# Two attention stages of a one-core megakernel: scores two tiles ahead with three buffers, and linear attention by row and column groups of the PE array

## What was changed

In the expert block's attention the score and statistics buffers become three; PE makes the scores of tile t+2 ahead of the transposes of tile t, and DVE takes the reciprocal of tile t before the softmax of tile t+2.

In the linear attention, the gate's four groups leave the first projection: two run after the sum of squares, two inside the loop. The squares are summed by four column groups with a 32-column head mask. Keys and queries of one tile are multiplied in four row groups of 32 features (two heads each, even and odd), with two masked copies of the queries instead of eight per chunk. The values are applied with the value columns as the stationary side, one column group of 32 per two heads, and both the even and the odd result are made for every feature; ACT scales the odd one by its feature's parity, DVE adds the even one, and PE transposes the sum back to tokens on partitions. Normalization of keys and queries goes by halves of the tokens, so that the loop's first half is ready first.

```diff
@@ -1373,9 +1375,9 @@
...
-        f_S = [view(12 * K + 512 * j, 4, P) for j in range(2)]
+        f_S = [view(o, 4, P) for o in (12 * K, 12 * K + 512, 14 * K + 512)]
         f_pT = [view(13 * K + 512 * j, HALF) for j in range(2)]
-        f_st = [view(14 * K + 16 * j, 3, 4) for j in range(2)]
+        f_st = [view(14 * K + 16 * j, 3, 4) for j in range(3)]
...
@@ -1455,9 +1457,10 @@
 
             pe.wait_ge(*S.at("f_vev", 2))
             sc(0)
+            sc(1)
             for t in range(TT):
-                if t + 1 < TT:
-                    sc(t + 1)
+                if t + 2 < TT:
+                    sc(t + 2)
                 turn(t)
                 if t:
                     values(t - 1)
...
 
             soft(0)
+            soft(1)
             for t in range(TT):
-                if t + 1 < TT:
-                    soft(t + 1)
                 dve.wait_ge(*S.at("f_exp", 4 * t + 4))
-                nc.vector.reciprocal(f_st[t % 2][:, 2, :], f_st[t % 2][:, 1, :]).then_inc(S["f_rec"], 1)
+                nc.vector.reciprocal(f_st[t % 3][:, 2, :], f_st[t % 3][:, 1, :]).then_inc(S["f_rec"], 1)
+                if t + 2 < TT:
+                    soft(t + 2)
                 if t >= 1:
                     heads_out(dve, t - 1)
             heads_out(dve, TT - 1)
...
@@ -1925,14 +1928,19 @@
...
-        t_qm = [view(26 * K + 2048 * j, DC, HPC, P) for j in range(2)]
-        t_S = [view(30 * K + 2048 * j, XH, P) for j in range(2)]
+        t_qm = [view(26 * K + 2048 * j, DC, 2, P) for j in range(2)]
+        t_odd = [view(26 * K + 512 + 2048 * j, DC, P) for j in range(2)]
+        t_oc = [view(26 * K + 768 + 2048 * j, DC, P) for j in range(2)]
+        t_S = [view(30 * K + 2048 * j, 4, DC, 2 * P) for j in range(2)]
...
@@ -1949,63 +1957,96 @@
...
             dense_pe(pe, "tp", [(P, [(t_w[n][:, k, m * P:(m + 1) * P], half(U[1], k, h)) for k in range(DC)])
-                                for n in range(4) for m in range(DC) for h in range(NH)], "a" * 16, list(range(8)))
-
-            pe.wait_ge(*S.at("tp_ev_a", 16))
+                                for n in range(3) for m in range(DC) for h in range(NH)], "a" * 12, list(range(8)))
+            pe.wait_ge(*S.at("t_hm", 2))
             for n in range(4):
                 pe.wait_ge(*S.at("t_sq", n + 1))
-                for t in range(TT):
-                    o = (n // 2) * P + t * XH + (n % 2) * HPC
-                    mm = nc.tensor.matmul(ps[:, 4, o:o + HPC], t_sq[n // 2][:, n % 2, t * P:(t + 1) * P], hmask,
+                for h in range(NH):
+                    mm = nc.tensor.matmul(ps[32 * n:32 * n + 32, 4 + h, :], t_hmask, half(t_sq[n // 2], n % 2, h),
                                           start=True, stop=True)
             mm.then_inc(S["t_ss"], 1)
+            pe.wait_ge(*S.at("tp_ev_a", 12))
             pe.wait_ge(*S.at("t_root", 1))
+            for t in range(TT):
+                mm = nc.tensor.transpose(ps[:, 6 + t // 4, (t % 4) * P:(t % 4 + 1) * P], t_sd2[:, t * P:(t + 1) * P], ident)
+            mm.then_inc(S["t_rT"], 1)
+
+            def gate(g):
+                m, h = g // 2, g % 2
+                if g >= 2:
+                    pe.wait_ge(*S.at("tp_ev_a", 12 + g - 1))
+                for k in range(DC):
+                    mm = nc.tensor.matmul(ps[:, (2 if g < 2 else 6) + h, :], t_w[3][:, k, m * P:(m + 1) * P], half(U[1], k, h),
+                                          start=(k == 0), stop=(k == DC - 1))
+                mm.then_inc(S["tp_mm"], 1)
+
+            gate(0)
+            gate(1)
             pe.wait_ge(*S.at("t_silu", 6))
...
             for g in range(8):
-                n, c, h = g // 4, (g // 2) % 2, g % 2
+                h, n, c = g // 4, (g // 2) % 2, g % 2
+                pe.wait_ge(*S.at("t_rn", n + 1))
                 if g >= 4:
                     pe.wait_ge(*S.at("t_qk", g - 3))
                 for t in range(4 * h, 4 * h + 4):
-                    mm = nc.tensor.transpose(ps[:, g % 4, (t % 4) * P:(t % 4 + 1) * P],
+                    mm = nc.tensor.transpose(ps[:, 4 + g % 4, (t % 4) * P:(t % 4 + 1) * P],
                                              t_rep[:, n, t, c * P:(c + 1) * P], ident)
                 mm.then_inc(S["t_nrm"], 1)
             pe.wait_ge(*S.at("t_vev", 4))
...
+
+            def sc(t):
+                pe.wait_ge(*S.at("t_qm", t + 1))
+                for c in range(DC):
+                    for r in range(4):
+                        if t and c == 0 and r % 2 == 0:
+                            pe.wait_ge(*S.at("t_mask", 2 * (t - 1) + r // 2 + 1))
+                        rows = slice(32 * r, 32 * r + 32)
+                        mm = nc.tensor.matmul(ps[:, r, c * D:(c + 1) * D], t_x[1][rows, c, t * P:(t + 1) * P],
+                                              t_qm[t % 2][rows, c].rearrange("p i q -> p (i q)"), start=True, stop=True)
+                        if c == DC - 1:
+                            mm.then_inc(S["t_s"], 1)
+
+            def weigh(t):
+                if t >= 2:
+                    pe.wait_ge(*S.at("t_oev", t - 1))
+                pe.wait_ge(*S.at("t_mask", 2 * t + 2))
+                for c in range(DC):
+                    cols = slice(c * D, (c + 1) * D)
+                    nc.tensor.matmul(ps[:, 4 + t % 2, cols], t_W0[:, c, :],
+                                     t_x[0][:, c, t * P:(t + 1) * P].unsqueeze(1).broadcast_to([P, 2, P]),
+                                     start=True, stop=False, skip_group_check=True)
+                    for r in range(4):
+                        o = c * P + 32 * r
+                        mm = nc.tensor.matmul(ps[32 * r:32 * r + 32, 4 + t % 2, cols], t_v[:, t, o:o + 32],
+                                              t_S[t % 2][:, r, c, :], start=False, stop=True, skip_group_check=True)
+                mm.then_inc(S["t_om"], 1)
+
+            def by_token(t):
+                pe.wait_ge(*S.at("t_pick", t + 1))
+                for c in range(DC):
+                    mm = nc.tensor.transpose(ps[:, 4 + t % 2, c * P:(c + 1) * P], t_oc[t % 2][:, c, :], ident)
+                mm.then_inc(S["t_tok"], 1)
+
+            sc(0)
             pe.wait_ge(*S.at("t_qk", 8))
-
-            def sc(t):
-                for b in range(4):
-                    if t:
-                        pe.wait_ge(*S.at("t_mask", 4 * (t - 1) + b + 1))
-                    pe.wait_ge(*S.at("t_qm", 2 * t + b // 2 + 1))
-                    nc.tensor.matmul(ps[:, b, :], t_x[1][:, b // 2, t * P:(t + 1) * P],
-                                     t_qm[t % 2][:, b // 2, 4 * (b % 2):4 * (b % 2) + 4, :].rearrange("p h q -> p (h q)"),
-                                     start=True, stop=True).then_inc(S["t_s"], 1)
-
-            sc(0)
             for t in range(TT):
                 if t + 1 < TT:
                     sc(t + 1)
-                if t >= 2:
-                    pe.wait_ge(*S.at("t_oev", t - 1))
-                for c in range(DC):
-                    nc.tensor.matmul(ps[:, 4 + t % 2, c * P:(c + 1) * P], t_x[0][:, c, t * P:(t + 1) * P],
-                                     t_W0[:, c, :], start=True, stop=False, skip_group_check=True)
-                    for hd in range(HPC * c, HPC * (c + 1)):
-                        if hd % 4 == 0:
-                            pe.wait_ge(*S.at("t_mask", 4 * t + hd // 4 + 1))
-                        mm = nc.tensor.matmul(ps[:, 4 + t % 2, hd * DK:(hd + 1) * DK], t_S[t % 2][:, hd, :],
-                                              t_v[:, t, hd * DK:(hd + 1) * DK], start=False,
-                                              stop=True, skip_group_check=True)
-                mm.then_inc(S["t_om"], 1)
+                if 1 <= t < 3:
+                    gate(t + 1)
+                weigh(t)
+                if t:
+                    by_token(t - 1)
+            by_token(TT - 1)
+
...
         def t_act(act):
             norm_act(act, "tn", U[1], U[2], 0)
-            for g in range(16):
-                n, m, h = g // 4, (g // 2) % 2, g % 2
-                act.wait_ge(*S.at("tp_mm", g + 1))
-                dst = (t_raw + [t_g])[n]
-                nc.scalar.copy(half(dst, m, h), ps[:, g % 8, :]).then_inc(S["tp_ev_a"], 1)
+            def copies(lo, hi):
+                for g in range(lo, hi):
+                    n, m, h = g // 4, (g // 2) % 2, g % 2
+                    act.wait_ge(*S.at("tp_mm", g + 1))
+                    dst = (t_raw + [t_g])[n]
+                    bank = g % 8 if n < 3 else (2 if g < 14 else 6) + h
+                    nc.scalar.copy(half(dst, m, h), ps[:, bank, :]).then_inc(S["tp_ev_a"], 1)
...
-            for n in range(4):
-                silu(n)
+
+            def square(n):
                 act.wait_ge(*S.at("t_silu", n + 1))
                 nc.scalar.activation(t_sq[n // 2][:, n % 2, :], t_x[n // 2][:, n % 2, :],
                                      ACT.Square).then_inc(S["t_sq"], 1)
+            copies(0, 8)
+            silu(0)
+            square(0)
```

(144 more changed lines are left out.)

3 lines of the change are left out of this document (2 added, 1 removed).

## What the kernel has to compute

```python
# third stage (expert block), its attention; H = 4 heads of 64, one key and value head
scores = jnp.einsum('bhsd,btd->bhst', Q, Kc) * scale
attn = jax.nn.softmax(scores, axis=-1)
out = jnp.einsum('bhst,btd->bhsd', attn, Vc)
...
# fifth stage (linear attention); 16 heads of dk = 16
q = l2norm(jax.nn.silu(short_conv(hidden_states @ Wq.T, conv_q)).reshape(b, l, h, dk))
k = l2norm(jax.nn.silu(short_conv(hidden_states @ Wk.T, conv_k)).reshape(b, l, h, dk))
v = jax.nn.silu(short_conv(hidden_states @ Wv.T, conv_v)).reshape(b, l, h, dk)
def step(W, chunk):
    q_c, k_c, v_c = chunk
    inter = jnp.einsum('bqhk,bhkv->bqhv', q_c, W)
    qk = jnp.einsum('bqhd,bkhd->bhqk', q_c, k_c) * mask
    intra = jnp.einsum('bhqk,bkhv->bqhv', qk, v_c)
    W_new = W + jnp.einsum('bchk,bchv->bhkv', k_c, v_c)
    return (W_new, inter + intra)
...
o = (o - mu) * jax.lax.rsqrt(var + EPS_LN) * ln_gamma + ln_beta
gate = hidden_states @ Wg.T
return o * gate @ Wo.T
```

## The kernel as it stood

| | us |
|---|---|
| time, median of 3 runs (1893.93 to 1897.09) | 1894.87 |
| the profiled execution's own time | 1896.26 |
| its span in the profile | 1894.6 |
| mean granted PE clock of it, share of full speed | 0.899 |

### Profiler output for the unedited kernel

The page is one execution under the profiler, slowest core; times in us unless marked ns, Lnnn a source line. Parts: engine busy times, 40 slices in busy tenths (PEclk is TensorE's granted clock), DMA queues, the critical chain, the costliest instruction groups (busy, mean ns, idle before and its releaser), DMA issues.

```text
span 1894.6 us, 24102 instructions
## 1 busy us (share of the span) xinstructions
PE 1665.3 (88%) x8807; PEld 801.0 (42%) x8824; DVE 1054.9 (56%) x1548; ACT 752.7 (40%) x1191; POOL 750.1 (40%) x484
## 2 busy tenths in 40 slices
PE   7999987968999999999988669999705979899998
PEld 4777754422222222222235344444402467544443
DVE  2444452558999999999972333222377553522121
ACT  1444422466766767767751221111414231121121
POOL 0444432078998999989972010000000032000000
PEclk8999986979999999999987669999856879699999
DMA  2111101012000001000004100110180100100110
GB/s 69 39 34 39 39 12 53 0 58 67 8 13 19 20 14 30 7 19 25 13 7 175 67 0 17 34 35 32 34 182 10 33 1 1 45 23 22 45 44 22
DMA packets 37896, 66.64 MB, mean 35 GB/s; under 512 B 13765, under 2 KB 24409, under 8 KB 36261
## 3 DMA queue, kind: packets, MB, share of 16 engines
q1 hardware_dynamic: 34612, 64.47, 11.6%
q10 hardware_dynamic: 3200, 1.07, 0.2%
HBM read 56.33 MB, written 9.20 MB: 35 GB/s over the span
## 4 chain that ended last, share of the span: by engine, by line
PE 53%; POOL 22%; issue 11%; DVE 9%; DMA 2%; ACT 1%; SPq 1%; DVEq 0%; POOLq 0%; ACTq 0%
POOL arena L1258 20%; PE ps L1478 6%; PE ps L2214 6%; PE ps L2225 6%; PE ps L201 4%; PE ps L1491 3%; PE ps L350 3%; PE ps L341 3%; PE ps L224 3%; PE ps L363 2%; PE ps L1989 2%; PE ps L376 2%; PE ps L2005 2%; PE ps L217 1%; PE ps L387 1%
## 5 line engine op out<-in xcount | busy, mean ns | idle before, releaser
L1258 POOL TENSOR_TENSOR arena<-arena 128x768 f32<-128x768 f32 x248 | 532.6, 2189 | 19.3 <-DVE arena L1175 19.3
L878 PE MATMUL ps<-arena 32*128 32x512 f32 x1520 | 315.5, 649 | 0.7 <-ACT arena L1063 0.7
L1178 DVE TENSOR_TENSOR arena<-arena,ps 128x1024 f32<-128x1024 f32 x248 | 301.8, 1217 | 10.8 <-POOL arena L1258 4.4
L2171 POOL TENSOR_TENSOR arena<-arena 128x1024 f32<-128x1024 f32 x16 | 29.9, 1897 | 431.5 <-DVE arena L2104 418.3
L1056 ACT ACTIVATE arena<-arena 128x1024 f32<-128x1024 f32 x124 | 131.1, 1057 | 135.3 <-DVE arena L1158 135.3
L1158 DVE TENSOR_TENSOR arena<-arena,ps 128x1024 f32<-128x1024 f32 x124 | 151.4, 1221 | 21.1 <-PE ps L889 8.4
L926 PE MATMUL ps<-arena 128*32 128x512 f32 (+15 forms) x1024 | 137.1, 608 | 9.4 <-DVE arena L1178 9.0
L1063 ACT ACTIVATE arena<-ps 128x1024 f32<-128x1024 f32 x124 | 127.1, 1025 | 22.1 <-PE ps L878 7.4
L1478 PE MATMUL ps<-arena 128*128 128x512 f32 x288 | 131.9, 602 | 1.0 <-ACT arena L1543 0.6
L1065 ACT ACTIVATE arena<-arena 128x1024 f32<-128x1024 f32 x124 | 131.1, 1057 | 3.9
L878 PEld LDWEIGHTS ps<-arena 32*128 32x128 f32 x1520 | 103.0, 185 | 66.5 <-issue 58.8
(11 more groups left out here) (307 smaller groups left out, 2388.4 us busy)
## 6 DMA issues: line engine op xcount, KB each, us to landing
arena<-ctxT SPq DMA_DIRECT2D x32, 257.0 KB, 3.0
arena<-ctxT SPq DMA_DIRECT2D x8, 1028.0 KB, 15.5
arena<-L_ffn_w SPq DMA_DIRECT2D x16, 512.0 KB, 4.3
arena<-ctx_rows SPq DMA_DIRECT2D x8, 960.0 KB
arena<-L_ffn_eW SPq DMA_DIRECT2D x8, 512.0 KB, 3.7
m_rows<-arena SPq DMA_DIRECT2D x12, 256.0 KB, 2.8
arena<-m_rows SPq DMA_DIRECT2D x32, 64.0 KB
m_yd<-arena SPq DMA_DIRECT2D x64, 32.0 KB, 2.3
```

The source lines that it names most:

```text
L878: mm = nc.tensor.matmul(ps[:, bank + jj, :], weights[r], m_row[r, n // CH % 2, n % CH, :], start=start, stop=True)
L1178: nc.vector.tensor_tensor(m_h[:, u, n % 2], m_xa[:, u, n % 2], ps[:, bank:bank + 2, :], ALU.add).then_inc(S["m_use"], 1)
L1258: nc.gpsimd.tensor_tensor(x, x, m_h[:, u, (n - 1) % 2].rearrange("p j d -> p (j d)")[:, own], ALU.mult).then_inc(S["m_kept"], 1)
```

## Measured

Run time went down by 2.7%.

| | before | after |
|---|---|---|
| time, median of 4 runs (us) | 1895.98 | 1844.8 |
| range (us) | 1893.93 to 1897.67 | 1841.15 to 1847.52 |
| span of the profiled execution (us) | 1894.6 | 1842.6 |
| its mean granted PE clock | 0.899 | 0.911 |

The ratio is 0.9729, 95% interval 0.9709 to 0.975: 51 us faster.

A forecast was written before the change was run, and what follows sets the result against it. Three serial stretches set the end, since every stage needs the one before: expert attention 11, linear attention before its loop 13, loop 22, sum 46 us; less 3 us for a lower clock gives 1852 us, range 1838 to 1868.

The forecast's parts named there:

- 3 us for the clock: Whole kernel: 3 us taken off the 46 us gain for a lower clock, since PE has more gaps.
- 11 us forecast: Expert block's attention: reciprocal's wait and most of the score product's share leave the ring, 11 us over eight tiles.
- 5.4 us a tile: Expert block's attention: reciprocal, normalization, transposes, values and copy stay on the ring, about 5.4 us against 6.90.
- The forecast's second item: Expert block's attention: most of the score product's share leaves the ring; no size of its own.
- 13 us forecast: Linear attention before its loop: sum of squares hides under DVE's convolutions, first scores about 1536 instead of 1549.24, 13 us.
- 42 us forecast: Linear attention's loop, 66.1 us before: 39 us for the tiles plus 3 us for the two gate groups.
- 4.9 us as a mean: Linear attention's loop: about 4.9 us a tile at mixed clock, instead of 8.3 us.
- masks and scores to close a ring: Linear attention's loop: the single set of score banks makes mask and scores a ring, about 4.9 us a tile.
- 2 us of loss forecast: Behind the linear attention's loop: a longer tail costing 2 us, counted within the loop's 22 us gain.
- The other side: Loop: row and column groups run serially at lower clock, some 16 us a tile, ending near 1930 us; slower 0.03.

The follow-up runs named there:

- a kernel with the root left in place and its last values at much the same clock: The changed kernel with the gate's four projection groups back in the first block and none before or in the loop: 1845.6 us, ratio 0.9739.

## Looking back

### Why the prediction was right in sum, and wrong in its terms

The main cause, with its number: in three stretches that the rest of the kernel waits for, the work that everything else waited for was moved forward or made cheaper. The expert block's attention went from 54.35 to 37.32 us, mostly because DVE no longer keeps a ready reciprocal behind the next tile's softmax: that order alone brought it to 39.36 us. The linear attention ahead of its loop went from 60.50 to 43.39 us, mostly because the squares that the normalization needs are ready earlier: with the narrow sum of squares kept it was 48.71 us. Its loop went from 66.06 us, all of it PE's busy time, to 45.18 us, as a tile at the upper level of the clock needs 3.84 us of PE and not 7.45. The part behind the loop grew from 17.33 to 22.16 us. That is 50.2 of the 52.0 us between the two traces; the measured times differ by 51.2 us. With only the expert block's part changed the kernel took 1881.11 us against 1898.92 on that chip, and its stretch was as short as in the full change. The loop's part was not run alone; what it is worth is read from the two traces.

**Where the gain lies: right.** The forecast named these stretches, said that each is on the path since every stage needs the one before, and put 46 us on them, less 3 us for the clock.

**The sum: partly luck.** The forecast's terms were 11, 13 and 22 us, the last with the longer tail in it. Measured are 17.0, 17.1 and 16.1 us (20.9 less 4.8). The first two were 6 and 4 us too small, the third 6 us too large, and the 3 us off for the clock had no loss to stand for in the whole. The errors cancel for the most part.

**Expert block's attention: 11 us forecast, 17.0 us measured; a mis-sized term, and the clock is what it lacked.** The forecast kept every PE product at its length in the trace of before, where this stretch ran at a granted clock of 0.59, near the lower of the two levels (1.2 GHz of 2.4). It got 5.4 us a tile (1.5 us less over eight tiles, which makes 12 us and not its 11), and while the clock is still low that is near the truth: 5.1 us a tile in the kernel with only the order on DVE changed. But then the clock goes up, and a tile is 3.81 us: transposes 0.66 for 1.12 us, values 1.02 for 1.92 us. The stretch's clock was 0.82. That the clock follows the work here is shown, not argued: the kernel before with 64 unread matmul instructions added to PE's gaps ran this stretch at clock 1.00 and took 1886.58 us, 12 us less than before (ratio 0.9933, interval 0.9915 to 0.9952). The Trainium skill says in TensorE: Matmul & The Clock Gate, What's actually happening, that "the default state is throttled, and activity releases the throttle". The filler run agrees: with more activity the granted clock of the stretch went from 0.59 to 1.00.

**What in the attention pays: half right.** The forecast named the reciprocal that waits behind the next tile's softmax. With that order alone, two buffers and one tile of lookahead kept, a tile is 3.81 us and the kernel took 1884.57 us (ratio 0.9915), not apart from the 0.992 with three buffers and two tiles ahead. The forecast's second item was that the lookahead takes the score product's share off the ring, the circle of steps in which each tile waits for the one before. The order does that too: once the reciprocal is free, normalization, transposes, values and copy make the ring. The scores then run while PE would wait anyway, and it still waits 1.65 us behind them.

**Ahead of the loop: 13 us forecast, 17.1 us measured, and the cause half wrong.** The forecast said that the sum of squares, as products in column groups, hides under the convolutions on DVE. Hidden it is, but what hides it is that it starts earlier, and the forecast had no term for that. Before, ACT copied all 16 projection groups ahead of its first SiLU and square, and PE's sum of squares began at 1522.87, 34.1 us behind the first projection; the last square ended only at 1528.83, behind the convolutions. After, SiLU and squares run between the copies, and the sum begins 22.6 us behind the first projection. With the narrow sum put back in the new order, the kernel took 1847.02 us, a ratio of 0.9728 where the full change has 0.9729, and the stretch was 48.71 us, 11.8 us shorter than before with a sum no cheaper than before. There even 11 us of narrow products ended ahead of the convolutions on DVE, and the reciprocal of the root came 37.2 us behind the first projection instead of 47.6. That is 10.4 of the 11.8 us. That the squares' earlier place does this is read from the traces: the same kernel also kept the gate's new place and the normalization by halves, and no run has the order on ACT alone. With the gate's projections all in the first block again the kernel had the ratio 0.9739 and this stretch 45.89 us, so the gate's place is not the main part. The column groups are worth at most 5.3 us in the stretch: with the narrow sum the two gate groups behind it came late and took 6.03 us instead of 3.60.

**The loop: 42 us forecast, 45.2 us measured.** At the upper level of the clock a tile is 3.84 us; the forecast had 4.9 us as a mean, and the mean of the loop less its two gate groups is 5.2 us, since the first tiles and the last value products ran at the lower level and the first ones waited for DVE's masks. The forecast had 1.3 us and 2 us for scores and values, measured are 1.07 and 2.40 us. Products in four row groups cost 1.15 us for 16 instructions of 256 columns, 0.072 us each; products in four column groups 0.64 us for 8, 0.080 us each, where the forecast took 0.065 us from another stage. It expected masks and scores to close a ring; in the later tiles PE has no idle time instead. The two gate groups took 1.8 us each, 3.6 us where the forecast had 3. The gate's full-width products took 3.60 us for 8 of 512 columns, 0.225 us for 256, at the upper level, so row groups are 3.1 times as fast here, and four column groups 2.8 times. The Trainium skill gives in TensorE: Matmul & The Clock Gate, Measured speedup vs the span model, 3.07 times for four row tiles and 2.38 times for three column tiles. The trace agrees on the row groups; for column groups the two are not the same case, three there and four here.

**Behind the loop: 2 us of loss forecast, 4.8 us measured; mis-sized.** Before, the root of the first half's layer norm ran at 1610.15 and the three scalings that need it were done by 1614.86, all under PE's last value products, which ended at 1615.30. After, the root stands on ACT behind the last tile's scaled copy and the eviction before it, both of which wait for PE's last values. Its input is ready at 1555.3, it runs at 1560.6, and three scalings of 1.23 us on DVE follow with nothing to hide them. With the root alone moved ahead of that copy, the time from the last mask to the stage's end fell from 30.8 to 28.4 us; a kernel with the root left in place and its last values at much the same clock took 30.0 us, so by these traces some 1.6 us of this are the root's. The rest of the tail stays, as the reciprocal and the scalings still wait on DVE behind the last tile. The clock there was 0.68, before 0.78.

**The 3 us taken off the gain for a lower clock: wrong for the whole.** The granted clock went from 0.59 to 0.82 in the attention, 0.79 to 0.96 ahead of the loop, 0.90 to 0.85 in the loop and 0.78 to 0.68 behind it, and from 0.899 to 0.911 over the kernel. It fell only in the loop and behind it.

**The other side.** Groups that run one after another at the lower clock would have made a loop tile some 16 us. No tile was near it; the slowest, at the lower clock, was 6.8 us (1517.88 to 1524.71).

### What to carry to other kernels

On an engine that takes its instructions in the order of the program, look first for an instruction that is ready and stands behind one that is not. Moving the reciprocal ahead of the next tile's softmax gave as much (ratio 0.9915) as that with more buffers and more lookahead (0.992). In the linear attention the new order, SiLU and squares between the copies above all, gave 11.8 us ahead of the loop with the sum of squares as costly as before. Where a stretch shows a granted clock near 0.6, size a shorter ring at both levels of the clock: sized at the lower level alone, the attention's gain came out as 11 us where 17 were measured. When a loop becomes short, look at what was hidden behind its last tile: a root and three scalings that had cost nothing before now held up the tail.

### What was not expected of the hardware

In the kernel before, PE was busy for 29.31 of the attention's 54.35 us, with gaps of 2.9 us a tile, and was granted the lower clock for most of it, 0.59 in the mean. The changed stretch had nearly the same share, 22.11 of 37.32 us, with gaps of 1.65 us a tile, and 0.82; what makes the difference between the two is not shown. And the kernel before became 12 us faster by 32 products that nothing reads.
